# A graph-attention kernel: the check of the adjacency values as squared sums on ScalarE, or as a running OR on VectorE

**Profile.** One profiled execution on the slowest core, in us unless ns is written; L12 is line 12 of the kernel. 1 busy time (PEld: TensorE's weight loads), 2 busy tenths in 40 slices (PEclk: granted clock), 3 DMA queues, 4 the chain that ended last, 5 costly groups with the idle time before them and its releaser, 6 DMA issues. The chain is left out here.

```text
span 2067.1 us, 97329 instructions
## 1 busy us (share of the span) xinstructions
PE 1786.5 (86%) x34600; PEld 1713.3 (83%) x34600; DVE 1747.1 (85%) x3873; ACT 1495.0 (72%) x4267; POOL 1174.4 (57%) x1800
## 2 busy tenths in 40 slices
PE   1579899998979989998998989999899989999990
PEld 0369788898979879998987979988898989999990
DVE  1168799998989989999997989999899998999891
ACT  3577678877867868877776867788787777777642
POOL 1544566665556646656664656656565665655453
PEclk9999999999989999999999989999999999999995
DMA  7165746876764777666676776688667667667610
GB/s 133 61 120 104 127 77 119 136 124 113 127 114 80 128 121 122 120 119 107 101 132 114 113 107 92 123 136 124 118 121 121 117 95 126 125 114 119 101 34 22
DMA packets 397153, 227.62 MB, mean 110 GB/s; under 512 B 281248, under 2 KB 363936, under 8 KB 396704
## 3 DMA queue, kind: packets, MB, share of 16 engines
q1 hardware_dynamic: 325536, 119.78, 36.3%
q0 software_dynamic: 36864, 67.13, 21.8%
q10 hardware_dynamic: 34304, 34.61, 5.2%
HBM read 186.84 MB, written 34.60 MB: 107 GB/s over the span
## 5 line engine op out<-in xcount | busy, mean ns | idle before, releaser
L1024 PE MATMUL acc<-vh,g_sb 128*128 128x130 f16 x16384 | 1536.6, 225 | 133.7 <-DVE att L855 85.8
L1027 PE MATMUL acc<-vh,mt 128*128 128x65 f16 x16384 | 1513.6, 196 | 19.7 <-issue 19.7
L1027 PEld LDWEIGHTS acc<-vh,mt 128*128 128x128 f16 x16384 | 1319.1, 100 | 21.6 <-issue 21.5
L1024 PEld LDWEIGHTS acc<-vh,g_sb 128*128 128x128 f16 x16384 | 1083.3, 99 | 162.3 <-issue 90.3
L791 DVE SCALAR_TENSOR_TENSOR g_sb<-na,bcol,mt 128x512 f16<-128x512 f32 x1184 | 821.5, 742 | 3.6
L628 ACT ACTIVATE ramp<-na,bcol_steep 128x512 bf16<-128x512 f32 x864 | 530.9, 720 | 140.2 <-PE na L1009 100.4
L638 ACT ACTIVATE scrap<-a,neg_half 128x1024 bf16<-128x1024 f16 x256 | 298.9, 1168 | 97.0 <-DMA a<-in_adj 85.3
L789 DVE TENSOR_TENSOR g_sb<-ramp,mt 128x512 f16<-128x512 bf16 x864 | 307.2, 420 | 46.3 <-PE acc L1027 33.8
L371 POOL TENSOR_TENSOR vh<-hb,hu_out 128x260 f32<-128x260 f32 x258 | 160.0, 641 | 173.0 <-ACT hu_out L585 161.8
L855 DVE SCALAR_TENSOR_TENSOR att<-e,cw,t 128x64 f32 (+1 forms) x512 | 191.5, 434 | 25.1 <-DVE e L849 23.9
L380 POOL TENSOR_TENSOR vh<-vh 128x260 f32 (+1 forms) x256 | 164.9, 666 | 53.0 <-ACT vh L610 29.5
(11 more groups left out here) (87 smaller groups left out, 1866.3 us busy)
## 6 DMA issues: line engine op xcount, KB each, us to landing
a<-in_adj POOLq DMA_DIRECT2D x256, 256.0 KB, 6.3
hu_in<-scratch_hu SPq DMA_DIRECT2D x32, 544.0 KB, 4.3
xin<-in_x SPq DMA_DIRECT2D x130, 128.0 KB, 4.0
x_res<-in_x SPq DMA_DIRECT2D x32, 512.0 KB, 5.3
out<-att ACTq DMA_DIRECT2D x32, 512.0 KB, 5.1
scratch_hu<-hu_out ACTq DMA_DIRECT2D x32, 408.0 KB, 8.6
scratch_hu<-hu_out ACTq DMA_DIRECT2D x32, 136.0 KB, 4.2
mt<-a SPq DMA_TRANSPOSE x256, 4.8
```

The costliest lines, as they stand in the source:

```text
L1024: pe.matmul(out[:, 0:2 * E1], gg, v[:, part, :, :].rearrange("p f e -> p (f e)"), start=(jt == 0 and part == 0), stop=False, skip_group_ch ...
L1027: ins = pe.matmul(out[:, 2 * E1:RW], mm, v[:, part, 1, :], start=False, stop=(jt == JT - 1 and part == 1), skip_group_check=True)
```

**Starting point.**

| what | value |
|---|---|
| median of 3 runs | 2070.15 us (2066.59 to 2077.73) |
| span of the profiled execution | 2067.1 us |
| TensorE matmul busy | 1786.5 us (86%) |
| VectorE busy | 1747.1 us (85%) |
| ScalarE busy | 1495.0 us (72%) |
| GpSimd busy | 1174.4 us (57%) |

**Reference program.**

```python
# x: (8, 2048, 256) f32; adj: (8, 2048, 2048) int32, values 0 or 1; H = 4 heads of E = 64
h = einsum('bnd,hde->bhne', x, W)
e_src = einsum('bhne,hte->bhtn', h, a_src)          # T = 5 edge types
e_dst = einsum('bhne,hte->bhtn', h, a_dst)
weight = sum over t of (adj == t + 1) * (e_src[t][:, None] + e_dst[t][None, :])
weight = leaky_relu(weight, 0.01)
weight = where(adj == 0, -1e9, weight)
attention = softmax(weight, axis=-1)
dst = einsum('bhij,bhje->bhie', attention, h) + bias
out = relu(dst) + h
out = layernorm_per_head(out) * ln_gamma + ln_beta
y = layernorm(x + out)
```

**Patch.** ScalarE's check is removed and VectorE gets one: the chunk's 1024 f16 values, read as 512 words of four bytes, are ORed into a running tile `met_adj`. At the end the tile is ANDed with the complement of two f16 ones, and a maximum that isn't 0 raises the flag. The checks of the next block stand between the mask tiles 5, 9 and 13 of a unit; the loop of the last blocks is cut so that block NB - 2 stands by itself.

```diff
+NOT_ONE = ~0x3C003C00
-        scrap = sb("scrap", [P, CH], BF16)
-        met_adj = sb("met_adj", [P, NB * CPB])
+        met_adj = sb("met_adj", [P, CH // 2], I32)
 ...
 ScalarE:
-            def check_chunk(g, k):
-                slot = k % A16_SLOTS
-                act.wait_ge(a16_in[slot], (g * 2 + k // A16_SLOTS + 1) * 16)
-                if not (isinstance(g, int) and g == 0 and k == 0):
-                    act.wait_ge(adj_checked, g * CPB + k)
-                stand(act)
-                act.activation(scrap[:], a16[:, slot, :], ACT.Square, bias=neg_half[:, 0:1],
-                               accum_out=met_adj[:, bass.ds(g * CPB + k, 1)]).then_inc(adj_checked, 1)
 ...
             copy_xT(1)
-            for k in range(CPB + 3):
-                check_chunk(0, k)
 ...
-                    for k in checks[:1]:
-                        check_chunk(g + 1, k)
                     after = (g + (h + 2) // H, (h + 2) % H, u + 2)
 ...
-                    for k in checks[1:]:
-                        check_chunk(g + 1, k)
 VectorE:
+            def check_chunk(g, k):
+                slot = k % A16_SLOTS
+                dve.wait_ge(a16_in[slot], (g * 2 + k // A16_SLOTS + 1) * 16)
+                stand(dve)
+                if not (isinstance(g, int) and g == 0 and k == 0):
+                    dve.wait_ge(adj_checked, g * CPB + k)
+                dve.tensor_tensor(met_adj[:], met_adj[:], a16[:, slot, :].bitcast(I32), ALU.bitwise_or)                    .then_inc(adj_checked, 1)
 ...
+            dve.memset(met_adj[:], 0).then_inc(consts_set, 1)
 ...
             add_bias(0, 0)
+            for k in range(CPB + 3):
+                check_chunk(0, k)
 ...
+                    checks = ((3,), (4, 5, 6), (7, 8, 9), (10,))[h]
+                    if last or isinstance(g, int) and g == NB - 2:
+                        checks = [] if last else [k for k in checks if k < CPB]
 ...
                     for jt in range(JT):
                         if g_too:
                             make_g(*after, u + 1, jt)
+                        if jt in (5, 9, 13) and jt // 4 - 1 < len(checks):
+                            check_chunk(g + 1, checks[jt // 4 - 1])
                         if jt == 7 and result:
                             reciprocals(u - 1)
 ...
-            with dve.Fori(NB - BPB, NB - 1) as g:
+            with dve.Fori(NB - BPB, NB - 2) as g:
                 step(g)
+            step(NB - 2)
             step(NB - 1, last=True)
 ...
-            for i, (met, op) in enumerate(((met_adj, ALU.max), (met_exp, ALU.max), (met_h, ALU.max),
-                                           (met_den, ALU.min))):
-                dve.tensor_reduce(worst[:, i:i + 1], met[:], AX.X, op).then_inc(viol_step_dve, 1)
+            dve.tensor_scalar(met_adj[:], met_adj[:], NOT_ONE, None, ALU.bitwise_and).then_inc(viol_step_dve, 1)
+            for i, (met, op) in enumerate(((met_exp, ALU.max), (met_h, ALU.max), (met_den, ALU.min))):
+                dve.tensor_reduce(worst[:, 1 + i:2 + i], met[:], AX.X, op).then_inc(viol_step_dve, 1)
             dve.wait_ge(viol_step_dve, 4)
+            dve.tensor_reduce(worst[:, 0:1], met_adj[:].bitcast(mybir.dt.uint32), AX.X, ALU.max).then_inc(viol_step_dve, 1)
+            dve.wait_ge(viol_step_dve, 5)
```

More of the change, by code:

```diff
@@ L486, in _ @@
                 load_chunk(0, k, False)
-            pool.wait_ge(consts_set, 9)
+            pool.wait_ge(consts_set, 10)
             pool.wait_ge(gamma_in, 32)
@@ L689, in finish_rows @@
                 act.dma_start(out_t[:, bass.ds(g * TPB, TPB), :], att_of(g)).then_inc(out_stored, 16)
-            act.wait_ge(consts_set, 9)
+            act.wait_ge(consts_set, 10)
             stand(act)
@@ L729, in step @@
                         high_parts(T - 1)
-                    checks = ((3,), (4, 5, 6), (7, 8, 9), (10,))[h]
-                    if last or isinstance(g, int) and g == NB - 2:
-                        checks = [] if last else [k for k in checks if k < CPB]
-                    for k in checks[:1]:
-                        check_chunk(g + 1, k)
                     after = (g + (h + 2) // H, (h + 2) % H, u + 2)
@@ L904, in _ @@
             ins.then_inc(consts_set, 1)
-            dve.wait_ge(consts_set, 9)
+            dve.wait_ge(consts_set, 10)
             dve.tensor_tensor(att[:, 0, 0, :], bias_bc[:], bias_bc[:], ALU.mult).then_inc(wa_done, 1)
@@ L963, in _ @@
             dve.wait_ge(wa_done, 2 * KD + 2)
-            for i, (met, op) in enumerate(((met_adj, ALU.max), (met_exp, ALU.max), (met_h, ALU.max),
-                                           (met_den, ALU.min))):
-                dve.tensor_reduce(worst[:, i:i + 1], met[:], AX.X, op).then_inc(viol_step_dve, 1)
+            dve.tensor_scalar(met_adj[:], met_adj[:], NOT_ONE, None, ALU.bitwise_and).then_inc(viol_step_dve, 1)
+            for i, (met, op) in enumerate(((met_exp, ALU.max), (met_h, ALU.max), (met_den, ALU.min))):
+                dve.tensor_reduce(worst[:, 1 + i:2 + i], met[:], AX.X, op).then_inc(viol_step_dve, 1)
             dve.wait_ge(viol_step_dve, 4)
-            for i, (most, op) in enumerate(((CH / 4.0, ALU.is_gt), (EXP_SQ, ALU.is_gt), (H_SQ, ALU.is_gt),
+            dve.tensor_reduce(worst[:, 0:1], met_adj[:].bitcast(mybir.dt.uint32), AX.X, ALU.max).then_inc(viol_step_dve, 1)
+            dve.wait_ge(viol_step_dve, 5)
+            for i, (most, op) in enumerate(((0.0, ALU.not_equal), (EXP_SQ, ALU.is_gt), (H_SQ, ALU.is_gt),
                                             (DEN_LEAST * 2.0, ALU.is_lt), (BIAS_SQ, ALU.is_gt))):
                 dve.tensor_scalar(broken[:, i:i + 1], worst[:, i:i + 1], most, None, op).then_inc(viol_step_dve, 1)
-            dve.wait_ge(viol_step_dve, 9)
+            dve.wait_ge(viol_step_dve, 10)
             dve.tensor_reduce(broken[:, 5:6], broken[:, 0:5], AX.X, ALU.max).then_inc(met_done, 1)
@@ L1029, in sums @@
                 return ins
-            pe.wait_ge(consts_set, 9)
+            pe.wait_ge(consts_set, 10)
             turn_x(0, 0)
```

**Outcome.** The kernel now needs 6.8% more time.

The changed kernel takes 2211.65 us (median of 4 runs, 2210.52 to 2215.26) where the kernel before takes 2070.39 us beside it: a ratio of 1.0676, 95% interval 1.0656 to 1.0696, 141 us slower. The forecast was 2110 us, 2070 to 2155 us.

What follows compares the result with a forecast made beforehand. VectorE and TensorE were taken to bound the 200 to 1700 us stage: 1365 + 127 = 1492 us of work plus 43 idle gives 1535, 35 more; the lighter stretch adds 5 to 10; together +40: 2110 us, range 2070 to 2155.

Steps and rivals of the forecast that it cites:

- VectorE and TensorE pace each other: Stage from 200 to 1700 us: VectorE busy 1365.07 and TensorE 1362.21 of 1500 us, so the two set the time.
- The price of the OR: Each 512-word OR on VectorE, between float ops of 412 ns and reductions of 1210 ns: about 680 ns, 640 net.
- The forecast's 127 us in 1500: Work added to VectorE in the stage from 200 to 1700 us: 198 ORs at 0.64 us, 127 us.
- 43 to 60 us of VectorE's waits can vanish, as ScalarE is freed: Stage from 200 to 1700 us: of VectorE's 135 us idle, waits for `hp` (42.6 us) and part of 21.1 us vanish.
- Half of the other idle time will be filled: Same stage: 75 to 92 us of VectorE's idle time, from drains between dependent ops and uneven units, is half filled.
- two of three checks of a unit stand ahead of `att`: In units with three checks, two precede `att` in program order, on the path TensorE waits for; no separate size given.
- The lighter stretch adds 5 to 10 us, start and tail hardly change: Behind the main stage the remaining checks add 5 to 10 us; the first eleven checks still wait for their chunks.

**Why the prediction of +40 us fell 101 us short.**

The main cause of the outcome is the 256 ORs on VectorE, which paces TensorE: each us of work that they added to VectorE's busy time cost 0.7 us. With no check at all the kernel took 2100 us, with ORs of one word per chunk 2118, of 256 words 2161 and of all 512 words 2212 us. So 111 of the 141 us come with the ORs, 94 of them from the length of the ops and 17 from their presence (209 ns each at one word) and the waits for chunks that come with them. The other 30 us or so stand already in the kernel without any check, where ScalarE is 293 us less busy than before.

- "VectorE and TensorE pace each other" held. TensorE's idle time that the writes of `att` end rose from 85.8 to 181.1 us.
- The price of the OR, forecast as 680 ns, 640 net of overlap with its neighbours, held, partly by luck. Undisturbed it takes 680 ns. The mean is 753 ns, since some ORs meet GpSimd's ops with inputs in SBUF and take 1.17 us and more, which the forecast left out; but neighbours overlap by more than it assumed, and net an OR took 602 ns: 154 us for 256, where the forecast has 164.
- The work that the forecast left out is that of other ops of VectorE. In 27 of the 32 blocks TensorE also makes the projections of later rows; they take 1644 us of the kernel before. In them VectorE was busy for 158 us more: 126 us for the ORs net, and 33 us because the writes of `att` had become longer. The forecast's 127 us in 1500 would be 139 here.
- "43 to 60 us of VectorE's waits can vanish, as ScalarE is freed" failed, and it is the larger of the two steps that made the error. VectorE's wait for ScalarE's read of `hp` (a projection by TensorE) stayed: 45 us in the 27 blocks before, 52 after, and 64 us with no check anywhere. That read waits for TensorE's projection, which comes behind the first quarter of a unit. Less work on ScalarE moved none of it.
- "Half of the other idle time will be filled" failed too. The rest of VectorE's idle time in the 27 blocks fell from 104 to 75 us, 28% less, where half was expected. Both steps together were to free 92 of 135 us, some 100 us of the 149 in the 27 blocks, and 22 us went. These some 80 us and the 19 us of work above make up nearly all of the miss. The interval from one `att` to the next that holds three ORs was the shortest before, 13.46 us, and took 3.03 of the block's 5.08 us, 0.92 of which it also took with no check anywhere.
- That freeing ScalarE could cost time was not in the forecast. With no check anywhere the kernel was 31 us slower than before (ratio 1.0148, interval 1.0120 to 1.0176), and putting ScalarE's check back beside the ORs made the changed kernel 14 us faster. In the traces the writes of `att` go with it: 191.5 us before, 216.1 us with no check anywhere, 226.8 us with the change, 205.5 us with both checks. Once a block, four of these writes meet a product of GpSimd. Before, GpSimd's next product, for `vh`, then waited for ScalarE's exponentials and started 3.9 us after the first write; with ScalarE freed it starts after 2.9 to 3.0 us and holds the last write (0.92 us each instead of 0.62). How much of the 31 us this carries was not isolated; in the kernel with both checks, blocks with and without that second meeting are equally long.
- Not in the sum at all: the lower clock of TensorE behind its waits. After one wait of 4.84 us the granted clock was 0.57 for 6.5 us. From 200 to 1700 us the mean fell from 0.95 to 0.93, that is from 137 to 198 us at 1.2 GHz, about 30 us of TensorE's full-speed time. Its part of the loss wasn't isolated by a run; with the checks moved behind `att` the mean was 0.95 again and the kernel slower still, so a loss of this size can come without it.
- The step "two of three checks of a unit stand ahead of `att`" pointed the right way, but two runs meant to weigh it can't. With the checks behind `att` GpSimd waited 205 us for them and the kernel took 2235.5 us. With all of them ahead of `att` VectorE's work was the same, its waits for chunks grew from 15.4 to 69.5 us, and the kernel took 2285.1 us. Work and waits ahead of `att` cost; the price of the place alone stays open.
- "The lighter stretch adds 5 to 10 us, start and tail hardly change" held: three lighter blocks took 10 us more, start and end stayed within 1 us.

**What to carry to other kernels.**

Where two engines are both 91% busy in the main stage, idle time on one of them isn't room: price an added op by what it adds to the engine's busy time, meetings and overlap included (here 602 ns net for an op of 680 ns), and expect most of it in the time, 0.7 of it here. Work taken from an engine that doesn't limit gave nothing here, and it shifts when that engine's consumers run; ask whom the earlier work will meet. A check that frees a buffer pins its place from both sides: too early it waits for the data, too late it holds the next load.

**What the runs showed of the hardware.**

- A two-input bitwise OR of int32 on 128 partitions took 209 ns for one word, 489 ns for 256 and 753 ns for 512 words on average, and 153, 418 and 680 ns with no GpSimd tensor op beside it. The 418 ns are those of a float op of the same size (412 ns for 256 elements).
- VectorE's writes of `att`, 128x64, took 0.22 us each with GpSimd still and 0.92 us each when they met two of its products. Both of their tensor inputs are in SBUF; the exclusive port pair that the Trainium skill describes, page "SBUF — State Buffer", section "Who interferes with whom", would make them wait so, and the durations agree.
- 294 us of work added to ScalarE, which was busy for 54% of the time, made a kernel 14 us faster.
